# Tile stages written out without loops, in a two-layer transformer with attention to a context and mixtures of experts

## The chip, the cores and the metric

The kernel runs on 1 core of one Trainium2 chip. A core has five engines: TensorE (PE; its weight loads are listed apart as PEld), VectorE (DVE), ScalarE (ACT), GpSimd (POOL) and SyncE (SP), each with its own queue of instructions. They meet at semaphores. The metric is the device time of one execution in microseconds (us); the median over several runs counts. The profile also shows the clock that TensorE was granted, as a share of full speed (1.00 is 2.4 GHz, 0.50 is 1.2 GHz).

## The reference

The input x has 4 batches of 512 tokens with 256 channels; beside it stands a context of 4 x 64 rows with 128 channels. All is float32.

```
x = x + L0_xattn(layernorm(x), ctx)   # causal self-attention, 16 heads of 16
                                      # + attention to the context, 16 heads of 16; then a projection
x = x + L0_ffn(layernorm(x))          # 16 experts of 128, each token to 4 of them,
                                      # + one shared expert for all tokens
x = x + L1_xattn(layernorm(x), ctx)   # attention to the context, 16 heads of 64
x = x + L1_ffn(layernorm(x))          # 8 experts of 512, each token to 2 of them
```

An expert computes down(up(x) * silu(gate(x))). The first router takes sigmoid scores, keeps the two best of four groups and then the four best experts, with weights normed to 2.5; the second takes the two largest logits and their softmax.

## The kernel before, in words

The 2048 tokens are 16 tiles of 128 (4 tiles per batch). The stages follow one another: load and first norm (0 to 26 us), self-attention (26 to 314, written out instruction by instruction), preparation of the context's keys and values (314 to 325), the first cross-attention by tiles (`stage_tiles0`, 325 to 457), routing of the first mixture (457 to 501), its experts (`stage_experts`, 501 to 727), the second cross-attention (`stage_tiles1`, 727 to 943), routing (943 to 961) and experts of the second mixture (961 to 1231).

A mixture sorts the tokens by expert. Each expert's tokens fill whole tiles of 128, so that one tile needs one expert's weights. At most 79 such tiles can be needed in the first mixture ((2048 x 4 + 16 x 127) // 128) and 39 in the second ((2048 x 2 + 8 x 127) // 128). The class `MoE` rounds these to 80 and 40, so that with the 16 tiles of the shared expert the total is even. `SourceRows` makes one-hot tables over these tiles (line 1678 on GpSimd, 1700 on VectorE), from which TensorE works out which token stands in which place (`FROM`). GpSimd then gathers the rows of a tile by an indirect DMA (line 1786), TensorE transposes them (`el_x`, 1893), multiplies by gate and up (`el_gu`, 1880), ScalarE and VectorE form the hidden values (`el_hid`, 1976), TensorE transposes these (`el_h`, 1911) and multiplies by the down weights (`el_y`, 1902). In the first mixture SyncE stores the result, in the second GpSimd adds it to the sums by an indirect DMA (line 1806).

Every tile stage is a skewed pipeline. In turn j an engine works on tile j at the pipeline's entrance and on tiles j-1, j-2, ... at later steps; the depth is 4 in the first cross-attention, 5 in the second, 3 in the mixtures (6 for SyncE's stores). The helper `skewed` (line 843) writes out the first turns, then a loop (`Fori`) whose body holds several turns (2 or 4 in the cross-attentions, 8 in the mixtures), then the last turns. All engines of a stage use it, save GpSimd in the second cross-attention and the mixtures, which is written out. In the loops the tile number is a register: addresses, semaphore values and the head's compare and branch (line 863) are register instructions on each engine. With 16 tiles the cross-attentions write out turns 0 to 7, loop twice over four turns and write out the rest; the first mixture's 96 tiles write out 8 turns and loop 1 + 10 times over eight (a pause between lets the source of the rows change from the shared expert's order to the gathered one); the second's 40 tiles write out 8 and loop 4 times.

TensorE needs the number of a tile's expert in a register, since it is part of the weights' address. It loads it from a table in SBUF (`EID`, line 1857, a TENSOR_LOAD). In written-out turns it loads one number for the tile at gate and up and one for the tile at down; at the head of a loop's iteration one load fetches ten numbers (`fetch`), and the body's turns use those.

In the first cross-attention the values of a batch's context stand in `g.B0`. GpSimd copies them into a buffer `vals` at each batch's first tile (line 985, semaphore `s_vals`), and TensorE's products of probabilities and values (line 1067) read the copy.

Of the kernel before, what the change touches and what calls it, by code (L numbers as in the profile page):

```python
# [19 lines left out]
P = 128  # L20
B, T, C = 4, 512, 256
NT = B * T // P
TPB = T // P
# [3 lines left out]
D0 = C // H  # L27
# [815 lines left out]
def skewed(eng, n, depth, unroll, turn, pause_at=None, pause=None, begin=None):  # L843

    def items(q, s):
        return [(q * unroll + (s - d), (s - d) % unroll, q + (s - d) // unroll) for d in range(depth + 1)]

    def some(j):
        return [x if 0 <= x[0] < n else None for x in items(0, j)]
    peeled = max(depth + 2, unroll)
    peeled += (n - peeled) % unroll
    cut = peeled if pause_at is None else peeled + max(pause_at - peeled, 0) // unroll * unroll
    for j in range(peeled):
        if j == pause_at:
            pause()
        turn(some(j))

    def loop(start, stop):
        if stop > start:
            with eng.Fori(0, (stop - start) // unroll) as i:
                if begin:
                    begin(i * unroll + start)
                for u in range(unroll):
                    turn(items(i, start + u), *((u,) if begin else ()))
    loop(peeled, cut)
    if pause_at is not None and pause_at >= peeled:
        pause()  # L870
    loop(cut, n)
    for j in range(n, n + depth):
        turn(some(j))
# [56 lines left out]
def stage_tiles0(nc, g, wr):  # L930
# [3 lines left out]
    with ExitStack() as st:  # L934
        def sb(name, shape, dt=FP32):
            return st.enter_context(nc.sbuf_tensor("x0_" + name, shape, dt))
# [10 lines left out]
        vals = sb("vals", [P, PAIRS, 2 * D0])  # L947
# [7 lines left out]
        s_bq, s_vals = sem("bq"), sem("vals")  # L955
# [5 lines left out]
        D, U = 4, TPB  # L961
        with nc.Block() as block:
            @block.sync
            def _(sp):
                def turn(items):
                    t, r, _ = items[0]
                    first_row = t * P if isinstance(t, int) else sp.snap(t * P)
                    sp.wait_ge(s_xn, t + 1)
                    sp.dma_start(g.rows[MOE0.name][bass.ds(first_row, P), :], xn[:, r % 2, :]).then_inc(s_stored[r % 2], 16)
                skewed(sp, NT, 0, 2, turn)  # L970
                for k in range(2):
                    sp.wait_ge(s_stored[k], 16 * NT // 2)

            @block.gpsimd
            def _(pool):
                def turn(items):
                    new, _, pv, wp, _ = items
                    if pv:
                        t, r, b = pv
                        if after(t, 2):  # L980
                            pool.wait_ge(s_o, t - 1)
                        nc.gpsimd.tensor_copy(y[:, r % 2, :], g.Y[:, t, :]).then_inc(s_y, 1)
                        if r == 0:
                            pool.wait_ge(s_o, t)
                            nc.gpsimd.tensor_copy(vals[:, :, :], g.B0[:, b, :, :]).then_inc(s_vals, 1)
                    if new:
                        t, r, _ = new
                        nc.gpsimd.tensor_tensor(g.X[:, t, :], g.X[:, t, :], g.bias_rows[:, 2 * C:3 * C], ALU.add)\
                            .then_inc(s_bias, 1)
                    if wp:  # L990
                        t, r, _ = wp
                        norm.pool(pool, t, r % 2)
                    if new:
                        t, r, _ = new
                        pool.wait_ge(s_rd, t + 1)
                        softmax_scale(nc, ex, rden, s_nrm, r % 2)
                skewed(pool, NT, D, U, turn)

            @block.tensor
            def _(pe):  # L1000
                def turn(items):
# [52 lines left out]
                    if pv:  # L1054
                        t, r, b = pv
                        pe.wait_ge(s_y, t + 1)
                        pe.wait_ge(s_ye, t)

                        for c in range(CC):
                            nc.tensor.matmul(y_ps[:, c * P:(c + 1) * P], y[:, r % 2, c * P:(c + 1) * P], const(g, "ident"),  # L1060
                                             start=c == 0, stop=False, skip_group_check=True)
                        pe.wait_ge(s_ev, 2 * t + 2)
                        pe.wait_ge(s_vals, b + 1)
                        for a in range(PAIRS):
                            c, q = divmod(a, 4)
                            rows = slice(2 * D0 * q, 2 * D0 * (q + 1))
                            last = nc.tensor.matmul(y_ps[rows, c * P:(c + 1) * P], vals[:, a, :],
                                                    eT[:, r % 2, a, :], start=False, stop=True, skip_group_check=True)
                        last.then_inc(s_o, 1)
                skewed(pe, NT, D, U, turn)  # L1070

            @block.scalar
            def _(act):
# [44 lines left out]
                skewed(act, NT, D, U, turn)  # L1118

            @block.vector  # L1120
            def _(dve):
# [31 lines left out]
                skewed(dve, NT, D, U, turn)  # L1153


def stage_tiles1(nc, g, wr, weights):
# [5 lines left out]
    with ExitStack() as st:  # L1162
# [23 lines left out]
        D, U = 5, TPB  # L1186
        with nc.Block() as block:
            @block.sync
            def _(sp):
# [16 lines left out]
                skewed(sp, NT, D, U, turn)  # L1206
# [37 lines left out]
            def _(pe):  # L1244
# [53 lines left out]
                skewed(pe, NT, D, U, turn)  # L1298

            @block.scalar  # L1300
            def _(act):
# [28 lines left out]
                skewed(act, NT, D, U, turn)  # L1330

            @block.vector
            def _(dve):
# [60 lines left out]
                skewed(dve, NT, D, U, turn)  # L1394
# [341 lines left out]
def stage_experts(nc, g, m, weights, loads_of_weights, gate_first, out=None):  # L1736


    I, R, U = m.inter, 4, 8
    DEPTH = 3  # L1740
# [7 lines left out]
    with ExitStack() as st:  # L1748
# [28 lines left out]
        with nc.Block() as block:  # L1777
# [42 lines left out]
            def _(sp):  # L1820
# [25 lines left out]
            def _(pe):  # L1846
# [7 lines left out]
                loaded = {}  # L1854

# [6 lines left out]
                def fetch(first):  # L1862
                    for k, e in enumerate(experts(first - DEPTH, U + DEPTH - 1)):
                        loaded[k - DEPTH] = e

                def expert(item, u, lag):
                    return experts(item[0], 1)[0] if u is None else loaded[u - lag]

                def turn(items, u=None):
                    enter, mid, hidden, leave = items  # L1870
                    e_mid = expert(mid, u, 1) if mid else None
                    e_leave = expert(leave, u, DEPTH) if leave else None
# [41 lines left out]
                skewed(pe, N, DEPTH, U, turn, first, routed, begin=fetch)  # L1914

            @block.scalar
            def _(act):
# [28 lines left out]
                skewed(act, N, DEPTH, U, turn)  # L1946

            @block.vector
            def _(dve):
# [28 lines left out]
                skewed(dve, N, DEPTH, U, turn)  # L1978
# [136 lines left out]
```

## Time and profile before

| what | before |
|---|---|
| median of 3 runs | 1230.13 us (1226.92 to 1235.45) |
| the profiled execution's own time | 1232.65 us |
| its span | 1230.9 us |
| mean granted clock | 0.907 |
| PE busy | 967.5 us, 79% |
| PEld busy | 614.2 us, 50% |
| DVE busy | 584.9 us, 48% |
| POOL busy | 566.4 us, 46% |
| ACT busy | 432.5 us, 35% |

The span runs from the first to the last recorded instruction; the own time adds 1.75 us around it. A busy share is a mean over stages with different limits, so each stage is read by itself. A row's releaser ("<-") is the event that came last before the operation began; "issue" is a wait for nothing that the profile shows. Register instructions are not counted as busy; a row with a q behind the engine's name is of its queue.

### The profile page before, as it was taken

Reading aid. Unit: us, or ns where it says so; the run is one execution under the profiler, and the core shown is the slowest. Engines: PE = TensorE matmul, PEld = TensorE weight load, DVE = VectorE, ACT = ScalarE, POOL = GpSimd, SP = SyncE. Lnnn points to the kernel's source line nnn. Section 1 sums busy time; section 2 is a strip of 40 time slices with the busy share of each in tenths; the row PEclk is TensorE's granted clock in tenths of the full one; section 3 lists DMA queues with packets and bytes.
Section 4 is the critical chain, followed back from the end, with each engine's and each line's share of the span. In section 5 each row is a group of like instructions: output and inputs, shape, how many; then the busy total and the mean of one; then the engine's idle time right before and its main releaser. Section 6 shows DMA issues by size and latency. Waiting matters only on the chain. (4 is left out here: it accounts for less than half of the span.)

```text
span 1230.9 us, 17022 instructions
## 1 busy us (share of the span) xinstructions
PE 967.5 (79%) x4852; PEld 614.2 (50%) x4853; DVE 584.9 (48%) x1393; ACT 432.5 (35%) x979; POOL 566.4 (46%) x703
## 2 busy tenths in 40 slices
PE   2466888878589969589999956788884399999994
PEld 2223333433367756366666633555553156666662
DVE  5343455554477748822222226888783522322221
ACT  2123455556145447434444421221220122222221
POOL 0414444433145530504444437777741546566552
PEclk9768999989699988679999988999997599999998
DMA  4326133330100012024545444322213513322333
GB/s 154 96 71 215 53 80 87 85 82 3 38 10 23 18 55 109 17 83 131 134 129 130 131 136 135 109 86 79 72 43 128 195 31 48 49 43 44 50 40 89
DMA packets 61224, 101.84 MB, mean 83 GB/s; under 512 B 12176, under 2 KB 50000, under 8 KB 60496
## 3 DMA queue, kind: packets, MB, share of 16 engines
q1 hardware_dynamic: 45152, 71.23, 18.1%
q0 software_dynamic: 15872, 29.54, 12.2%
q8 instruction: 28, 0.46, 0.2%
q10 hardware_dynamic: 144, 0.38, 0.1%
q14 instruction: 28, 0.23, 0.1%
HBM read 70.44 MB, written 32.57 MB: 84 GB/s over the span
## 5 line engine op out<-in xcount | busy, mean ns | idle before, releaser
L1961 DVE COPY el_hT<-el_h 128x128 f32<-128x128 f32 (+1 forms) x136 | 55.7, 410 | 310.6 <-PE el_h L1911 310.6
L1786 POOL DMA_INDIRECT el_xg<-rows_l,FROM x120 | 115.2, 960 | 126.5 <-PE el_x L1893 112.8
L1880 PE MATMUL el_gu<-gate_up_sb_l,el_xT 128*128 x320 | 146.4, 601 | 1.8 <-ACT el_xT L1933 1.8
L1927 ACT ACTIVATE el_sil<-el_gu 128x128 f32<-128x128 f32 (+1 forms) x136 | 50.5, 371 | 229.3 <-PE el_gu L1880 229.3
L580 ACT ACTIVATE sa_pT<-sa_ps_unit 128x512 f32<-128x512 f32 (+1 forms) x176 | 91.8, 559 | 109.9 <-PE sa_ps_unit L463 109.7
L1880 PE MATMUL el_gu<-shared_weights,el_xT 128*128 x384 | 110.9, 412 | 11.1 <-issue 7.5
L331 POOL TENSOR_SCALAR_AFFINE_SELECT sa_pT<-sa_pT 128x256 f32<-128x256 f32 (+1 forms) x96 | 45.5, 482 | 133.4 <-ACT sa_pT L580 133.4
L638 DVE CUSTOM_DVE_ANT_0 sa_masked<-sa_ps_s,sa_mask 128x384 bf16<-128x384 f32 (+1 forms) x128 | 75.1, 620 | 39.8 <-PE sa_ps_s L448 39.8
L463 PE MATMUL sa_ps_unit<-sa_stack 99*128 99x512 bf16 (+3 forms) x256 | 64.5, 309 | 37.2 <-DMA sa_stack<-sa_mrow 36.9
L1880 PEld LDWEIGHTS el_gu<-shared_weights,el_xT 128*128 128x128 f32 x384 | 66.6, 193 | 49.1 <-issue 43.8
L1880 PEld LDWEIGHTS el_gu<-gate_up_sb_l,el_xT 128*128 128x128 f32 x320 | 58.5, 193 | 61.3 <-issue 61.3
L922 POOL TENSOR_TENSOR x_ex<-x_ex,x_rden 128x1024 f32<-128x1024 f32 x32 | 60.8, 1900 | 60.3 <-DVE x_rden L918 60.3
L1215 POOL DMA_INDIRECT x_got<-sorted_y_l,SLOT x64 | 65.5, 1023 | 30.0 <-POOLq L2059 14.9
L1902 PE MATMUL el_y<-shared_weights,el_hT 128*128 x320 | 75.9, 380 | 1.7 <-DVE el_hT L1961 1.7
L1806 POOL DMA_INDIRECT sums<-el_yg,INTO x40 | 64.6, 1615 | 27.2 <-issue 10.9
L448 PE MATMUL sa_ps_s<-sa_stack 96*128 96x128 bf16 (+3 forms) x256 | 68.9, 329 | 0.2
L1795 POOL DMA_INDIRECT el_wg<-weights_by_token,FROM x40 | 38.0, 949 | 67.1 <-DVE el_wcol L1970 65.8
L1288 PE MATMUL x_ps_o<-B,x_eT 128*128 128x256 f32 (+1 forms) x256 | 66.3, 419 | 0.0
L634 DVE TENSOR_REDUCE sa_mx<-sa_ps_s 128x2 f32<-128x512 f32 (+1 forms) x48 | 32.1, 689 | 69.4 <-PE sa_ps_s L448 69.4
L1902 PEld LDWEIGHTS el_y<-shared_weights,el_hT 128*128 128x128 f32 x320 | 57.8, 190 | 8.8 <-issue 2.7
L1272 PE MATMUL x_ps_sc<-A,x_cT 128*128 (+1 forms) x128 | 61.1, 623 | 0.9 <-ACT x_cT L1309 0.9
L463 PEld LDWEIGHTS sa_ps_unit<-sa_stack 99*128 99x128 bf16 x256 | 22.8, 99 | 77.7 <-DMA sa_stack<-sa_mrow 39.8
(235 smaller groups left out, 1923.1 us busy)
## 6 DMA issues: line engine op xcount, KB each, us to landing
sorted_y_l<-el_yg SPq DMA_DIRECT2D x96, 128.0 KB, 2.5
split_keys<-sa_parts SPq DMA_DIRECT2D x16, 384.0 KB, 2.5
sa_stack<-split_keys SPq DMA_DIRECT2D x32, 192.0 KB
shared_weights<-gate_up_l SPq DMA_DIRECT2D x1, 4352.0 KB, 13.9
sa_stack<-split_keys SPq DMA_DIRECT2D x32, 128.0 KB
rows_l<-x_xn SPq DMA_DIRECT2D x32, 128.0 KB, 1.7
shared_weights<-down_l SPq DMA_DIRECT2D x8, 512.0 KB, 3.9
down_sb_l<-down_l SPq DMA_DIRECT2D x1, 2176.0 KB, 8.6
```

The costliest lines, as they stand in the source:

```text
L448: last = nc.tensor.matmul(bank[:, h - lo, :], stack[:KEYS, k, QUERY, h, i * P:w], stack[:KEYS, k, KEY, h, :w], start=hi - lo == 1, stop=Tr ...
L463: last = nc.tensor.matmul(unit[n % 3][:, (h - lo) * w:(h - lo + 1) * w], stack[:, k, KEY, h, j * P:(j + 1) * P], stack[:, k, QUERY, h, j * ...
L580: nc.scalar.activation(pT[j][:, lo:hi, :], unit[n % 3][:, :(hi - lo) * w].rearrange("p (h t) -> p h t", h=hi - lo), ACT.Exp).then_inc(s_ex, 1)
L638: nc.vector.tensor_tensor_reduce(masked[:, n % 3, :w], s_ps[n % 3][:, :w], mask[:, T - w:], 1.0, NEG, ALU.add, ALU.max, mx[:, group % 2, i ...
L922: nc.gpsimd.tensor_tensor(ex[:, k, :, :], ex[:, k, :, :], rden[:, k, :].unsqueeze(2).broadcast_to([P, H, S]), ALU.mult)\
L1215: nc.gpsimd.indirect_dma_start(got[:, t % R, e, :], None, sorted_y, bass.IndirectOffsetOnAxis(ap=g.SLOT[:, t, e:e + 1], axis=0))\
L1272: last = nc.tensor.matmul(sc[:, n * T:(n + 1) * T], cT[:, r % 2, c, :], g.A1[:, c, b, n * T:(n + 1) * T], start=c == 0, stop=c == CC - 1)
L1288: last = nc.tensor.matmul(o_ps[:, :C], eT[:, r % 2, a, :], g.B1[:, b, a, :], start=a == 0, stop=a == PAIRS - 1)
L1786: nc.gpsimd.indirect_dma_start(xg[:, t % R, :], None, g.rows[m.name], bass.IndirectOffsetOnAxis(ap=g.FROM[:, t - first:t - first + 1], axi ...
L1806: nc.gpsimd.indirect_dma_start(g.sums, bass.IndirectOffsetOnAxis(ap=g.INTO[:, t:t + 1], axis=0), yg[:, t % R, :], None, compute_op=ALU.add ...
L1880: last = nc.tensor.matmul(gu_ps[r % 2][:, n:n + w], xT[:, r % 2, c, :], gate_up[:, e_mid, c, n:n + w], start=c == 0, stop=c == CC - 1)
L1902: last = nc.tensor.matmul(y_ps[r % 2][:, :C], hT[:, r % 2, j, :], down[:, e_leave, j, :], start=j == 0, stop=j == IC - 1)
```

## The change

`skewed` no longer makes loops: every engine's turns are written out, so tile numbers, buffers and semaphore values are constants. Its arguments for the unrolling go. `MoE.tiles` is the bound itself, 79 and 39. TensorE fetches the experts' numbers in groups of eight, at the turn in which the first tile of the group needs its number; the registers serve the product with gate and up, and two turns later the one with down. The copy of the values, its buffer and its semaphore go, and TensorE reads `g.B0`. SyncE's last wait counts how many tiles used each output buffer, as 95 and 39 are no multiples of 4. The load and norm stage keeps its loops.

```diff
@@ -39,8 +39,7 @@
     def __init__(self, name, experts, top, inter, dense):
         self.name, self.experts, self.top, self.inter = name, experts, top, inter
 
-        bound = (B * T * top + experts * (P - 1)) // P
-        self.tiles = bound + (bound + dense * NT) % 2
+        self.tiles = (B * T * top + experts * (P - 1)) // P
         self.dense = dense
         self.dense_tiles = dense * NT
         self.all_tiles = self.tiles + self.dense_tiles
@@ -840,37 +839,17 @@
                 n += 1
 
 
-def skewed(eng, n, depth, unroll, turn, pause_at=None, pause=None, begin=None):
-
-
-
-
-    def items(q, s):
-        return [(q * unroll + (s - d), (s - d) % unroll, q + (s - d) // unroll) for d in range(depth + 1)]
-
-    def some(j):
-        return [x if 0 <= x[0] < n else None for x in items(0, j)]
-    peeled = max(depth + 2, unroll)
-    peeled += (n - peeled) % unroll
-    cut = peeled if pause_at is None else peeled + max(pause_at - peeled, 0) // unroll * unroll
-    for j in range(peeled):
+def skewed(n, depth, turn, pause_at=None, pause=None):
+
+
+
+
+    def item(t):
+        return (t, t, t // TPB) if 0 <= t < n else None
+    for j in range(n + depth):
         if j == pause_at:
             pause()
-        turn(some(j))
-
-    def loop(start, stop):
-        if stop > start:
-            with eng.Fori(0, (stop - start) // unroll) as i:
-                if begin:
-                    begin(i * unroll + start)
-                for u in range(unroll):
-                    turn(items(i, start + u), *((u,) if begin else ()))
-    loop(peeled, cut)
-    if pause_at is not None and pause_at >= peeled:
-        pause()
-    loop(cut, n)
-    for j in range(n, n + depth):
-        turn(some(j))
+        turn([item(j - d) for d in range(depth + 1)])
...
@@ -980,9 +958,6 @@
                         if after(t, 2):
                             pool.wait_ge(s_o, t - 1)
                         nc.gpsimd.tensor_copy(y[:, r % 2, :], g.Y[:, t, :]).then_inc(s_y, 1)
-                        if r == 0:
-                            pool.wait_ge(s_o, t)
-                            nc.gpsimd.tensor_copy(vals[:, :, :], g.B0[:, b, :, :]).then_inc(s_vals, 1)
                     if new:
                         t, r, _ = new
                         nc.gpsimd.tensor_tensor(g.X[:, t, :], g.X[:, t, :], g.bias_rows[:, 2 * C:3 * C], ALU.add)\
...
@@ -1060,14 +1035,13 @@
                             nc.tensor.matmul(y_ps[:, c * P:(c + 1) * P], y[:, r % 2, c * P:(c + 1) * P], const(g, "ident"),
                                              start=c == 0, stop=False, skip_group_check=True)
                         pe.wait_ge(s_ev, 2 * t + 2)
-                        pe.wait_ge(s_vals, b + 1)
                         for a in range(PAIRS):
                             c, q = divmod(a, 4)
                             rows = slice(2 * D0 * q, 2 * D0 * (q + 1))
-                            last = nc.tensor.matmul(y_ps[rows, c * P:(c + 1) * P], vals[:, a, :],
+                            last = nc.tensor.matmul(y_ps[rows, c * P:(c + 1) * P], g.B0[:, b, a, :],
                                                     eT[:, r % 2, a, :], start=False, stop=True, skip_group_check=True)
                         last.then_inc(s_o, 1)
-                skewed(pe, NT, D, U, turn)
+                skewed(NT, D, turn)
 
             @block.scalar
             def _(act):
...
@@ -1834,9 +1808,9 @@
                         sp.wait_ge(s_ye, t + 1)
                         sp.dma_start(g.sorted_y[m.name][bass.ds(first_row, P), :], yg[:, r % R, :]).then_inc(s_out[r % R], 16)
                 if not add_up:
-                    skewed(sp, N, LAG, U, turn, first, routed)
+                    skewed(N, LAG, turn, first, routed)
                 for k in range(R):
-                    sp.wait_ge(s_out[k], 16 * (N // R))
+                    sp.wait_ge(s_out[k], 16 * len(range(k, N, R)))
                 if add_up:
                     sp.dma_start(out.rearrange("(a b) c -> a (b c)", a=P), g.sums[:B * T, :].rearrange("(a b) c -> a (b c)", a=P))\
                         .then_inc(s_final, 16)
...
                 loaded = {}
+                BATCH = 8
 
                 def experts(tile, n):
                     return nc.values_load_multi_w_load_instructions(
@@ -1859,17 +1834,16 @@
                         max_val=m.experts - 1 + m.dense,
                         skip_runtime_bounds_check_because="the routing makes them with a minimum against the last expert")[1]
 
-                def fetch(first):
-                    for k, e in enumerate(experts(first - DEPTH, U + DEPTH - 1)):
-                        loaded[k - DEPTH] = e
-
-                def expert(item, u, lag):
-                    return experts(item[0], 1)[0] if u is None else loaded[u - lag]
-
-                def turn(items, u=None):
+                def expert(t):
+                    if t not in loaded:
+                        batch = range(t, min(t + BATCH, N))
+                        loaded.update(zip(batch, experts(t, len(batch))))
+                    return loaded[t]
+
+                def turn(items):
...
                         last.then_inc(s_ht, 1)
-                skewed(pe, N, DEPTH, U, turn, first, routed, begin=fetch)
+                skewed(N, DEPTH, turn, first, routed)
 
             @block.scalar
             def _(act):
```

The other places where `skewed` is called change in the same way.

Two places where the instructions' order changes. First TensorE in the first mixture, where a loop's iteration begins before; the rows are line, instruction and tile (ISA stands for a further instruction of the queue, here on registers). Before:

```order
L1911 MATMUL el_h<-consts,el_hid 128x128
L863 REGISTER_ALU
L863 COMPARE_AND_BRANCH
L863 UNCONDITIONAL_BRANCH
L863 ISA
L1857 TENSOR_LOAD EID
L1880 ISA
L1880 MATMUL el_gu<-shared_weights,el_xT 128x256
```

Now, where a group of eight numbers is loaded:

```order
L1876 ISA
L1876 MATMUL el_y<-down_sb_l,el_hT 128x256
L1885 MATMUL el_h<-consts,el_hid 128x128
L1832 TENSOR_LOAD EID
L1854 ISA
L1854 MATMUL el_gu<-shared_weights,el_xT 128x256
```

The compare and the branches went, and the load stands straight between the hidden values' transpose and the next product; it fetches eight numbers, not ten. The address that depends on the expert's number is still worked out in registers.

Second VectorE in the second cross-attention, at the start of a turn, before:

```order
L896 BN_AGGR x_norm_mv<-x_norm_st 128x2
L1339 REGISTER_ALU
L1354 ISA
L1354 SCALAR_TENSOR_TENSOR X<-x_got,WK,X 128x256
L927 TENSOR_SCALAR x_xn<-x_norm_x,x_norm_mv,x_norm_rstd 128x256
L1350 ISA
```

Now:

```order
L875 BN_AGGR x_norm_mv<-x_norm_st 128x2
L1328 SCALAR_TENSOR_TENSOR X<-x_got,WK,X 128x256
L906 TENSOR_SCALAR x_xn<-x_norm_x,x_norm_mv,x_norm_rstd 128x256
L1328 SCALAR_TENSOR_TENSOR X<-x_got,WK,X 128x256 x2
L1328 SCALAR_TENSOR_TENSOR x_cnorm_x<-x_got,WK,X 128x256
```

The register instructions between the operations went; the operations and their order are the same.

## Rows read from the trace of the kernel before

**Rows 1.** Windows: length; busy us (count) of PE, PEld, DVE, ACT, POOL; PEclk; DMA.

```profile
382.00:437.00 55.00, 51.84 (x407) 39.45 (x400) 42.65 (x73) 28.06 (x64) 29.56 (x42) 1.00 0.06 20
...
537.00:727.00 190.00, 177.08 (x842) 128.07 (x840) 46.70 (x189) 92.52 (x282) 75.85 (x80) 1.00 0.48 128
...
805.00:877.00 72.00, 58.95 (x244) 40.83 (x242) 58.74 (x97) 16.94 (x31) 55.85 (x68) 0.93 0.26 79
...
976.00:1231.00 255.00, 236.03 (x878) 144.88 (x878) 63.98 (x160) 54.75 (x120) 138.70 (x117) 0.97 0.30 50
```

**Rows 2.** Chain of waits, second mixture: start us, us, engine, tile, line.

```profile
1011.20 3.44 PE el_gu L1880 x8
1014.86 1.73 PE el_y L1902 x8
1017.02 3.44 PE el_gu L1880 x8
```

**Rows 3.** Timeline of PE, first mixture: start us, us, operation; idle time before in brackets.

```profile
541.07 1.12 PE L1880 MATMUL el_gu<-shared_weights,el_xT 128*128 x4
...
542.97 1.12 PE L1880 MATMUL el_gu<-shared_weights,el_xT 128*128 x4
...
545.01 1.13 PE L1880 MATMUL el_gu<-shared_weights,el_xT 128*128 x4 [0.15 <-issue]
...
546.99 1.13 PE L1880 MATMUL el_gu<-shared_weights,el_xT 128*128 x4
```

**Rows 4.** Timeline of PE, a later loop head of the first mixture.

```profile
654.60 1.13 PE L1880 MATMUL el_gu<-shared_weights,el_xT 128*128 x4
...
657.26 1.13 PE L1880 MATMUL el_gu<-shared_weights,el_xT 128*128 x4 [0.77 <-issue]
...
659.24 1.12 PE L1880 MATMUL el_gu<-shared_weights,el_xT 128*128 x4
```

**Rows 5.** Waits of PE, first mixture: us in total, times, longest us.

```profile
PE el_gu L1880 <- issue: 7.5, 11, 0.8
```

**Rows 6.** Register loads of line 1857: all, first head, later head (ns min/median/max).

```profile
L1857 PEldq TENSOR_LOAD <-EID x47: 294/312/1489, 526.8 to 1210.5; - x47
...
L1857 PEldq TENSOR_LOAD <-EID x1: 1236/1236/1236, 543.6 to 543.6; - x1
...
L1857 PEldq TENSOR_LOAD <-EID x1: 1455/1455/1455, 655.6 to 655.6; - x1
```

**Rows 7.** Line 927 in second cross-attention, 768 to 806 and 807 to 905 us.

```profile
L927 DVE TENSOR_SCALAR x_xn<-x_norm_x,x_norm_mv,x_norm_rstd x3: 1989/1989/1992, 773.9 to 796.9; 128x256 f32<-128x256 f32 x3
...
L927 DVE TENSOR_SCALAR x_xn<-x_norm_x,x_norm_mv,x_norm_rstd x9: 1808/1990/1991, 808.3 to 903.5; 128x256 f32<-128x256 f32 x9
```

**Rows 8.** Timeline of DVE, a loop turn of the second cross-attention.

```profile
841.99 0.42 DVE L1392 TENSOR_TENSOR x_norm_x<-X,x_ps_o 128x256 f32<-128x256 f32 x1 [0.50 <-issue]
...
843.34 0.48 DVE L1354 SCALAR_TENSOR_TENSOR X<-x_got,WK,X 128x256 f32 x1 [0.18 <-issue]
```

**Rows 9.** Line 1130 in the first cross-attention, 358 to 383 and 383 to 440 us.

```profile
L1130 DVE TENSOR_TENSOR x_norm_x<-X,x_ps_w x4: 421/422/423, 358.3 to 378.6; 128x256 f32<-128x256 f32 x4
...
L1130 DVE TENSOR_TENSOR x_norm_x<-X,x_ps_w x8: 420/422/422, 385.7 to 433.9; 128x256 f32<-128x256 f32 x8
```

**Rows 10.** Line 1976 in the loop of the first mixture, 559 to 718 us.

```profile
L1976 DVE TENSOR_TENSOR el_hid<-el_sil,el_gu x79: 276/277/288, 560.5 to 717.0; 128x128 f32<-128x128 f32 x79
```

**Rows 11.** Line 985, the copy of the values.

```profile
L985 POOL COPY x_vals<-B x4: 400/400/401, 347.2 to 429.2; 128x256 f32<-128x256 f32 x2, 128x256 f32 x2
```

**Rows 12.** Line 1678, one-hot products on GpSimd.

```profile
L1678 POOL TENSOR_TENSOR el_at_tile<-el_at,consts x16: 832/1500/2169, 502.0 to 969.5; 128x640 bf16<-128x640 bf16 x8, 128x160 bf16<-128x160 bf16 x8
```

**Rows 13.** Page, costly groups: count, busy us, mean ns, idle before and releaser.

```profile
L1786 POOL DMA_INDIRECT el_xg<-rows_l,FROM x120 | 115.2, 960 | 126.5 <-PE el_x L1893 112.8
```

**Rows 14.** DMA queues, self-attention, 26 to 314 us: packets, MB, share of 16 engines.

```profile
q8 instruction: 11, 0.18, 0.3%
```

**Rows 15.** Waits of PE, self-attention, the list's first row.

```profile
PE sa_ps_unit L463 <- DMA sa_stack<-sa_mrow: 36.9, 7, 11.2
```

More of the change, by code:

```diff
@@ L946, in stage_tiles0 @@
         eT = sb("eT", [P, 2, PAIRS, P])
-        vals = sb("vals", [P, PAIRS, 2 * D0])
         y = sb("y", [P, 2, C])
@@ L969, in turn @@
                     sp.dma_start(g.rows[MOE0.name][bass.ds(first_row, P), :], xn[:, r % 2, :]).then_inc(s_stored[r % 2], 16)
-                skewed(sp, NT, 0, 2, turn)
+                skewed(NT, 0, turn)
                 for k in range(2):
@@ L1117, in turn @@
                             .then_inc(s_ye, 1)
-                skewed(act, NT, D, U, turn)
+                skewed(NT, D, turn)
             @block.vector
@@ L1152, in turn @@
                         softmax_sum(nc, dve, ex, den, rden, s_den, s_rd, t, r % 2)
-                skewed(dve, NT, D, U, turn)
+                skewed(NT, D, turn)
 def stage_tiles1(nc, g, wr, weights):
@@ L1205, in turn @@
                         sp.dma_start(g.sums[bass.ds(first_row, P), :], norm.x[:, r % 2, :]).then_inc(s_kept[r % 2], 16)
-                skewed(sp, NT, D, U, turn)
+                skewed(NT, D, turn)
                 for k in range(2):
@@ L1297, in turn @@
                         last.then_inc(s_lg, 1)
-                skewed(pe, NT, D, U, turn)
+                skewed(NT, D, turn)
             @block.scalar
@@ L1329, in turn @@
                         nc.scalar.activation(ex[:, r % 2, :, :], ex[:, r % 2, :, :], ACT.Exp).then_inc(s_ex, 1)
-                skewed(act, NT, D, U, turn)
+                skewed(NT, D, turn)
             @block.vector
@@ L1393, in turn @@
                         norm.vector(dve, t, r % 2, s_x)
-                skewed(dve, NT, D, U, turn)
+                skewed(NT, D, turn)
 def stage_route(nc, g, m, layer, weights, prepare=None):
@@ L1736, in stage_experts @@
 def stage_experts(nc, g, m, weights, loads_of_weights, gate_first, out=None):
-    I, R, U = m.inter, 4, 8
+    I, R = m.inter, 4
     DEPTH = 3
@@ L1860, in experts @@
                         skip_runtime_bounds_check_because="the routing makes them with a minimum against the last expert")[1]
-                def fetch(first):
-                    for k, e in enumerate(experts(first - DEPTH, U + DEPTH - 1)):
-                        loaded[k - DEPTH] = e
-                def expert(item, u, lag):
-                    return experts(item[0], 1)[0] if u is None else loaded[u - lag]
-                def turn(items, u=None):
+                def expert(t):
[4 more added lines that the diff above has]
+                def turn(items):
                     enter, mid, hidden, leave = items
-                    e_mid = expert(mid, u, 1) if mid else None
-                    e_leave = expert(leave, u, DEPTH) if leave else None
+                    e_mid = expert(mid[0]) if mid else None
+                    e_leave = expert(leave[0]) if leave else None
                     if mid:
@@ L1945, in turn @@
                             nc.scalar.activation(yg[:, r % R, :], y_ps[r % 2][:, :C], ACT.Copy).then_inc(s_ye, 1)
-                skewed(act, N, DEPTH, U, turn)
+                skewed(N, DEPTH, turn)
             @block.vector
@@ L1977, in turn @@
                             .then_inc(s_hid, 1)
-                skewed(dve, N, DEPTH, U, turn)
+                skewed(N, DEPTH, turn)
 def build(nc, d, out):
```

8 lines of the change are left out of this document (4 added, 4 removed).

## The prediction, made before the changed kernel ran

> **What bounds the kernel now.** I read the stages first, then in each stage the engine that never rests, then what stops that engine at the heads of the loops. The table by stage [rows 1] has one row for each of the four stretches that the change rewrites. In the first cross-attention (382 to 437 us) TensorE is busy 51.84 of 55.00 us; in the first mixture (537 to 727) 177.08 of 190.00, at a granted clock of 1.00 (2.4 GHz); in the second cross-attention (805 to 877) no engine is full: VectorE 58.74 and TensorE 58.95 of 72.00; in the second mixture (976 to 1231) TensorE has 236.03 of 255.00.
>
> The chain of waits through the second mixture is TensorE alone: its gate-and-up product starts at 1011.20 and again at 1017.02 [rows 2], so 5.82 us a tile, and the list goes on so through the loop's heads. There is no pause to win there.
>
> The first mixture is not so even. Two written-out tiles start at 541.07 and 542.97, 1.90 us apart; then the first loop begins, where the next product starts 2.04 later with a wait of 0.15 put down to "issue", and the one after it 1.98 later [rows 3]. At the head of a later iteration the distance is 657.26 - 654.60 = 2.66 us, with a wait of 0.77, and the next 1.98 [rows 4]. The list of TensorE's waits adds these up: 7.5 us in 11 waits [rows 5]. What TensorE waits for is its own queue's register load of ten expert numbers, which the profile does not show as a releaser: one such load takes 1.236 us at 543.6 and 1.455 at 655.6, against 0.294 to 0.312 for one number [rows 6]. At the first head it begins 0.63 us after the product at 542.97, at the later one 1.0 after the product at 654.60, since registers and branch come first.
>
> In the second cross-attention the repeating VectorE operation of a turn recurs every (796.9 - 773.9)/2 = 11.50 us while the turns are written out, and every (903.5 - 808.3)/8 = 11.90 us in the loop [rows 7]. The loop's surplus shows as idle time called "issue" ahead of operations that had none before: 0.50 and 0.18 us [rows 8]. In the first cross-attention the same reading gives (378.6 - 358.3)/3 = 6.77 us written out, and (433.9 - 378.6)/8 = 6.91 in the loop [rows 9].
>
> **The change part by part.** The sum is made against the profiled execution's 1232.65 us; the median of the three runs is 1230.13, 2.5 lower, and the forecast is moved by that.
>
> *One routed tile less in the first mixture.* A tile's steady distance is 1.90 us [rows 3]: **-1.9**. No routed token needs it, and the stage's end moves by it whatever ends it.
>
> *One tile less in the second mixture.* **-5.8** [rows 2], on TensorE's unbroken chain. The gathers and the final adds of that tile go with it, off the path.
>
> *Loop heads of the first mixture.* Over the loop, 79 tiles take 717.0 - 560.5 = 156.5 us, 78 distances of 2.006 [rows 10]; at 1.904 they would take 148.5, so 8.0 us belong to the heads there. The first head adds 0.15 and 0.08, so **-8.2** in all; the 7.5 us of waits [rows 5] and eleven times the 0.08 by which the next tile is late give 8.4, the same thing. What replaces them is a load of eight numbers every eighth turn, at the first head's place but with no registers or branch ahead of it. From one number (0.30) and ten (1.236) a number is worth 0.104 us, so eight take 1.03; from the slowest ten (1.455) 0.128 and so 1.20. At the first head the product came 0.17 us after the load's end, and was due at 542.97 + 1.90 = 544.87, so a load that starts at 543.6 may last 1.10. Eight numbers fit with 0.07 to spare or miss by 0.10. I take nothing, as the first head is the nearer row (no branch there); the upper end is 12 loads x (0.10 + 0.08) = 2.2 us given back.
>
> *Loop heads of the second mixture.* Its loads lie under a product of 3.44 us [rows 2], and so do eight numbers. Zero.
>
> *Loop turns of the second cross-attention.* Eight turns at 11.50 in place of 11.90: **-3.2**. Between 1.4 (if only the 0.18 ahead of the sum goes in each turn) and 5.4 (if 0.50 and 0.18 go in all eight) [rows 8]; the two paces are measured over whole turns, so I take theirs. VectorE's turn stays the limit: the order of its operations is the same, with the register work gone.
>
> *Loop turns of the first cross-attention.* Eight turns, 0.14 each: **-1.2**; the lower end is nothing, if the pace of 6.77 was that of the start.
>
> *The copy of the values.* Four copies of 0.400 us on GpSimd [rows 11], one in each fourth turn. GpSimd is busy 29.56 of 55.00 us in that stretch [rows 1], and the turn is TensorE's; the product that waited for the copy now reads the same values where they were. Zero. Were that cover gone, the four would be worth 1.6.
>
> *Shorter one-hot tables.* Of the 16 products on GpSimd the eight wide ones (640 elements, 8 x 80 tiles) take up to 2169 ns and the eight narrow ones (160, 4 x 40 tiles) from 832 [rows 12], so (2169 - 832)/480 = 2.8 ns an element. With 79 and 39 tiles they are 8 and 4 elements shorter: 8 x 8 x 2.8 and 8 x 4 x 2.8 ns, together **-0.3**, on the path between routing and the first tile. VectorE's comparisons shrink beside them.
>
> Sum: 1.9 + 5.8 + 8.2 + 3.2 + 1.2 + 0.3 = 20.6 us. The profiled execution would be 1212.0, the median 1209.5. I forecast 1210 us.
>
> **The rivals.** *The loads still stop TensorE.* If a load of eight starts as late as at the later heads (1.0 us after the product before), it ends 2.03 to 2.20 after it, and with 0.17 more the next product is 0.30 to 0.47 late, with the 0.08 of the tile behind it 0.38 to 0.55; over 12 loads 4.6 to 6.6. Time: 1214 to 1216. For it: only a branch was taken away, and the room at the first head was short by 0.13. Against: that head is the very order the change has everywhere. Chance 0.12. The Trainium skill's page "Runtime: NRT & Kernel Launch", section "Instruction fetch mechanics", sets a register load at about 200 ns a register, bulk or not, which would make eight of them 1.6 us, 0.5 over the room, and the time by that about 1217. This case's trace disagrees with that price: ten took 1.236 and 1.455 [rows 6].
>
> *The gathers need the pauses.* In the first mixture the gathers and stores could be the true pace, so that without pauses 2.0 us a tile remains, by waits on rows that have not landed. All of the 8.0 would stay: 1217.5. For it: each tile brings a gather and a store, in the stretch with the densest work on TensorE. Against: GpSimd, which issues the gathers, was idle 112.8 us waiting for TensorE to free the buffer [rows 13], and seven of eight tiles already ran at 1.90. Chance 0.06.
>
> *The straight code must be fetched, and shows.* This one ends on the other side. The loops' code was fetched once or twice; written out, every turn is new. In the self-attention, written out already, TensorE's 1393 products brought 11 blocks of instructions [rows 14], 127 products a block; the two mixtures hold 842 + 878 products, and the cross-attentions' stretches 407 in about 8 and 244 in about 6 of 16 turns [rows 1], so some 1460 more: 3180, or 25 blocks at most. The 11 blocks took 0.3% of 16 engines over 288 us, 13.8 us, so 1.26 us a block [rows 14]. If each stopped TensorE for that long, 31.5 us, and the time would be 1241; it decides for slower from 0.82 us a block on (20.6/25). Against: in the self-attention TensorE's list of waits names no "issue" at all, and begins with a DMA that brings data [rows 15]. Chance 0.05. By the same page and section of the Trainium skill the sequencer fetches the following block while it executes this one and mostly hides it, while a taken branch out of the window stalls; the self-attention agrees with the first half, and nothing here singles out the second.
>
> **How the numbers follow.** Forecast 0.77, that is 1206 to 1214 with the bounds above (2.2 given back and the cross-attentions at their lower ends above; 1.2 more from the second cross-attention and the noise of the median below). The range reaches to the loads and the gathers above, 1219, and to 1203 below, as runs of this kernel lie up to 5 us apart; it leaves out the fetch case and little else. One per cent is 12.3 us, about what can be told from no change: faster means below 1217.8. The forecast and most of the load rival lie there: 0.84. Within 1%: part of the load rival, the gathers, and the fetch case up to its break-even and a little beyond: 0.13. Slower by over 1%: the fetch case with other engines' blocks on top: 0.03.
>
> **What would show it.** In the profile after: the gate-and-up product of the first mixture every 1.90 us without a wait for "issue" (if some 12 of them remain, the loads did it; if the waits name a gather or a store, the gathers did); 95 tiles from first to last in about 181 us; 5.82 us a tile in the second mixture, one fewer; a VectorE turn of 11.5 us through the whole of the second cross-attention, and 6.8 in the first; the copy gone and no one later for it; more instruction blocks, and no wait for "issue" on TensorE where they land. The prediction is wrong if a turn's pace in the cross-attentions was set by something that the loop only went along with, or if a written-out stage waits at places that the loops did not have.

## The result: a gain of 0.7%, 8.7 us where 20.6 were forecast

| | before | changed |
|---|---|---|
| median | 1231.06 us (10 runs) | 1222.39 us (1219.11 to 1227.24, 10 runs) |
| ratio | | 0.9931, 95% interval 0.9909 to 0.9953 |
| span of the profiled execution | 1230.9 us | 1224.2 us |

The kernel is faster, clear of its interval, but within 1% and outside the forecast range of 1203 to 1219. A repeat in a later set of runs gave 0.9937 (0.9916 to 0.9957).

First the same windows as [rows 1], of the changed kernel (length; busy us and count of PE, PEld, DVE, ACT, POOL; granted clock; DMA share; GB/s), whose stages lie up to 7 us earlier towards the end:

```profile
382.00:437.00 55.00, 51.74 (x404) 39.48 (x403) 42.51 (x73) 28.10 (x66) 28.95 (x40) 1.00 0.06 20
537.00:727.00 190.00, 173.81 (x828) 125.62 (x825) 45.19 (x185) 91.14 (x277) 74.93 (x79) 1.00 0.42 127
805.00:877.00 72.00, 56.71 (x257) 39.31 (x257) 59.40 (x102) 19.16 (x34) 57.27 (x70) 1.00 0.27 80
976.00:1231.00 255.00, 229.63 (x856) 140.66 (x854) 59.89 (x156) 52.21 (x116) 133.93 (x113) 0.96 0.28 49
```

TensorE's busy time in the first mixture fell from 177.08 to 173.81 us, and yet that stage did not get shorter. TensorE's timeline at the second group of expert numbers, to be held against [rows 3] and [rows 4] (start us, us, operation, idle time before it in brackets):

```profile
541.72 1.12 PE L1854 MATMUL el_gu<-shared_weights,el_xT 128*128 x4
...
543.63 1.12 PE L1854 MATMUL el_gu<-shared_weights,el_xT 128*128 x4
...
546.73 1.13 PE L1854 MATMUL el_gu<-shared_weights,el_xT 128*128 x4 [1.22 <-issue]
...
548.63 1.13 PE L1854 MATMUL el_gu<-shared_weights,el_xT 128*128 x4
...
550.54 1.13 PE L1854 MATMUL el_gu<-shared_weights,el_xT 128*128 x4
```

Tiles still follow at 1.90 us, but the product whose number comes with a new group starts 3.10 us after the one before, after a wait of 1.22. The waits of TensorE from 520 to 740 us (us in total, times, longest), where [rows 5] had 7.5 us in 11:

```profile
PE el_gu L1854 <- issue: 13.5, 12, 1.6
```

The product itself (ns min/median/max, first and last start in us), and the loads of the first and of the second mixture, which answer to [rows 6]:

```profile
L1854 PE MATMUL el_gu<-shared_weights,el_xT x380: 379/379/792, 526.4 to 721.8; 128*128 x190
...
L1832 PEldq TENSOR_LOAD <-EID x12: 1922/2221/2236, 524.2 to 707.6; - x12
...
L1832 PEldq TENSOR_LOAD <-EID x5: 1697/1932/1936, 973.3 to 1157.8; - x5
```

The loads that I had put at 1.03 to 1.20 us take 2.2 us in the first mixture and 1.9 in the second. Eight numbers take longer than ten did before (1.236 and 1.455). Four instants split the spans of the profiled executions without remainder (all in us; the column for single loads is the changed kernel with its numbers loaded one by one, told below):

| stretch | before | changed | changed, single loads | forecast change |
|---|---|---|---|---|
| start to the first gate-and-up product | 528.1 | 526.4 | 525.8 | -1.4 |
| first mixture, first to last such product | 193.2 | 195.4 | 183.2 | -10.1 |
| to the second mixture's first | 254.7 | 253.6 | 250.5 | -3.3 |
| second mixture, first to last | 230.1 | 224.3 | 224.3 | -5.8 |
| to the end | 24.8 | 24.5 | 24.6 | 0 |
| span | 1230.9 | 1224.2 | 1208.4 | -20.6 |

The second mixture gave its 5.8 us to the last tenth. The first mixture, with one tile less and no loops, got 2.2 us longer, which is 12.3 away from the forecast. That is most of the miss.

### The profile page after: what moved, and what is told of

Read it like the earlier page. It is cut to its first block and busy times, and to the rows that moved or that the text cites. A ratio compares the mean times of both kernels' runs of the same rounds, so it can differ in the third digit from the quotient of the medians.

```text
span 1224.2 us, 15571 instructions
## 1 busy us (share of the span) xinstructions
PE 954.0 (78%) x4821; PEld 605.0 (49%) x4821; DVE 578.7 (47%) x1387; ACT 429.9 (35%) x973; POOL 559.0 (46%) x695
## 5 line engine op out<-in xcount | busy, mean ns | idle before, releaser
L1854 PE MATMUL el_gu<-gate_up_sb_l,el_xT 128*128 x312 | 142.8, 601 | 2.7 <-issue 1.5
L1854 PE MATMUL el_gu<-shared_weights,el_xT 128*128 x380 | 109.7, 412 | 15.9 <-issue 13.5
L462 PE MATMUL sa_ps_unit<-sa_stack 99*128 99x512 bf16 (+3 forms) x256 | 65.1, 311 | 36.3 <-DMA sa_stack<-sa_mrow 35.9
L1246 PE MATMUL x_ps_sc<-A,x_cT 128*128 128x512 f32 x128 | 63.6, 643 | 0.9 <-ACT x_cT L1283 0.9
L1950 DVE TENSOR_TENSOR el_hid<-el_sil,el_gu 128x128 f32<-128x128 f32 (+1 forms) x134 | 53.2, 397 | 17.0 <-ACT el_sil L1901 16.3
```

What stands on the lines that cost most here:

```text
L462: last = nc.tensor.matmul(unit[n % 3][:, (h - lo) * w:(h - lo + 1) * w], stack[:, k, KEY, h, j * P:(j + 1) * P], stack[:, k, QUERY, h, j * ...
L1246: last = nc.tensor.matmul(sc[:, n * T:(n + 1) * T], cT[:, r % 2, c, :], g.A1[:, c, b, n * T:(n + 1) * T], start=c == 0, stop=c == CC - 1)
L1854: last = nc.tensor.matmul(gu_ps[r % 2][:, n:n + w], xT[:, r % 2, c, :], gate_up[:, e_mid, c, n:n + w], start=c == 0, stop=c == CC - 1)
```

## The experiments

**What makes a group's load slow.** The table of numbers stands behind three spare words (`EID_PAD`). A loop's head fetched ten numbers from three tiles before its first, so from word 8k of the table; the change fetches eight from word 8k + 3. My theory after the result was that the word at which a group starts sets its price. The rival, which the prediction's sum had used, was a price per number.

Four spare words in the changed kernel:

```diff
-EID_PAD = 3
+EID_PAD = 4
```

> The changed kernel with three spare numbers ahead of the experts' table made four, so that each group of eight starts at word 8k+4 and no longer at 8k+3. Theory 1 (a load that starts at an odd word is paid number by number, 8 x 0.275 = 2.2 us; one that starts at an even word is paid in pairs, as the ten of the kernel before took 1.45, which is 5 x 0.29): eight take 4 x 0.29 = 1.16 us in the first mixture, the 12 waits of 1.0 to 1.2 us ahead of the gate-and-up product shrink to 0.2 at most, and the time falls by 11 to 14 us, to about 1210. Rival, a load costs by the register however it starts (the ten were quick for another reason, the loop's address in a register): the load stays at 2.2 us and the time at 1222.

Two spare words (`EID_PAD = 2`) in the changed kernel:

> The changed kernel with two spare numbers ahead of the table: groups of eight start at word 8k+2, a multiple of 8 bytes but not of 16. Theory 1 with pairs: 1.16 us a load, as with four spare numbers. If the grain were four numbers (16 bytes), the load would take longer than with four spare numbers, some 1.4 to 1.5 us, and leave waits of about 0.4 us in the first mixture. Rival of cost by register alone: 2.2 us and 1222 us.

Four spare words in the kernel before, so that its loop heads start at word 8k + 1:

> The kernel before with four spare numbers ahead of the table in place of three: the loop heads' loads of ten numbers then start at an odd word. Theory 1: they take 10 x 0.275 = 2.75 us in the first mixture (1.45 before), 1.3 us more at each of 11 heads, and the time rises by 12 to 15 us to about 1245. Rival of cost by register alone or of the loop's address: the loads stay at 1.45 us and the time at 1231.

Measured:

| kernel | start of a group | median us | ratio to before | 95% interval |
|---|---|---|---|---|
| changed, 4 spare words | 8k + 4, eight numbers | 1213.58 | 0.9835 | 0.9802 to 0.9869 |
| changed, 2 spare words | 8k + 2, eight numbers | 1225.20 | 0.9917 | 0.9888 to 0.9945 |
| before, 4 spare words | 8k + 1, ten numbers | 1256.44 | 1.0188 | 1.0148 to 1.0229 |

The loads in the first mixture (in the kernel before, its loop's heads from 550 us on) are one line of each kernel's trace: ns min/median/max, first and last start. First the changed kernel with four spare words, where TensorE's list of waits from 520 to 740 us no longer names "issue":

```profile
L1832 PEldq TENSOR_LOAD <-EID x12: 588/597/1287, 524.6 to 695.6; - x12
```

With two:

```profile
L1832 PEldq TENSOR_LOAD <-EID x12: 1916/2209/2237, 526.2 to 708.8; - x12
```

The kernel before with four, and the waits it brought TensorE from 520 to 760 us:

```profile
L1857 PEldq TENSOR_LOAD <-EID x10: 2826/3103/3125, 556.1 to 721.4; - x10
```

```profile
PE el_gu L1880 <- issue: 26.5, 11, 2.5
```

The start decides. But the grain is not a pair, as I had written: at word 8k + 2 nothing is gained (2209 ns), and at 8k + 4 eight numbers take 597 ns, half of what pairs would. These times fit one rule: a load that starts at a multiple of four words of the table (16 bytes) takes four numbers at a time, about 0.3 us a step, and one that starts at any other word tried takes each number alone, 0.28 to 0.31 us each in this mixture. It stays so to the load's end, although a start at 8k + 2 reaches a multiple of four after two numbers. The rule also reads the ten of before: two fours and two single ones, four steps, 1.24 to 1.49. A group of seven at the end of an aligned table has one four and three single ones, four steps: 1287 ns, the longest in that row.

In the kernel before, moved by one word, the heads' ten single steps took 3.1 us and TensorE's waits grew from 7.5 to 26.5 us. It lost 1.9%, more than the 1.1% that I had expected: a step took 0.31 rather than 0.275 us, and the stage grew from 193.2 to 217.9 us, 5.7 more than these waits did. The trace shows where those went. After five of these long waits TensorE ran at half clock; one such place (granted clock 0.69 in 578 to 580 us and 0.50 in the next two, where the kernel before had 1.00 from 550 to 700 us):

```profile
577.32 1.13 PE L1880 MATMUL el_gu<-shared_weights,el_xT 128*128 x4 [2.50 <-issue]
...
579.31 2.06 PE L1880 MATMUL el_gu<-shared_weights,el_xT 128*128 x4
```

From such a head to the next took 18.96 to 19.14 us (four times; the fifth is the last head), from the others 17.53 to 17.81. At 1.2 to 1.3 us each, by my estimate, the five make up the 5.7. The changed kernel, with waits of 0.8 to 1.3 us, kept 1.00 from 537 to 722 us.

**The same price by two ways.** If that is the rule, sixteen numbers from an aligned start cost what four cost from another: four steps. Groups of sixteen with four spare words:

```diff
-EID_PAD = 3
+EID_PAD = 4
...
-                BATCH = 8
+                BATCH = 16
```

> The changed kernel with four spare numbers ahead of the table and groups of sixteen in place of eight. If a load that starts at a multiple of four words is paid by fours at 0.295 us, sixteen numbers take 4 x 0.295 = 1.18 us, half of what eight at an odd start took (2.2), and TensorE is late by 0.1 to 0.2 us at 6 places of the first mixture. If the quick load of eight came from something that ends at eight numbers, sixteen take 2.4 us or more and TensorE waits 1.3 us at each place.

Groups of four with the three spare words of the change (`BATCH = 4`):

> The changed kernel with three spare numbers as it has, but groups of four. Every group starts at word 4k+3, so each number is paid alone: 4 x 0.275 to 0.295 = 1.1 to 1.2 us a load, as long as sixteen at a start that is a multiple of four. By the prediction's room of 1.10 us TensorE is late by 0 to 0.2 us at each of 24 loads, 1 to 4 us in all in the first mixture. If the start doesn't matter and a load of four is one read, 0.3 us and no wait.

Each ran once (1211.14 and 1213.36 us), so only their traces are read. The loads and TensorE's waits from 520 to 740 us, first of sixteen aligned numbers:

```profile
L1832 PEldq TENSOR_LOAD <-EID x6: 1297/1391/1913, 522.9 to 679.1; - x6
...
PE el_gu L1854 <- issue: 1.6, 5, 0.7
```

Of four that start at an odd word:

```profile
L1832 PEldq TENSOR_LOAD <-EID x24: 992/1270/1329, 523.6 to 704.6; - x24
...
PE el_gu L1854 <- issue: 1.0, 3, 0.4
```

The last group of the aligned run has fifteen numbers, three fours and three single ones, six steps: 1913 ns. Four steps took 1.39 and 1.27 us, near each other though one brings four times the numbers. Neither ends at 1.18; a step is 0.32 to 0.35 in this stretch, 0.25 to 0.28 in the second mixture. These loads also try the prediction's room of 1.10 us: at 1.27 us the list names 3 waits of 24, 1.0 us in all, and the stage ran 2.3 us longer than with single loads (185.5 against 183.2), 0.1 for each load. So the room was read rightly; what I put into it was wrong.

**Are the loads the whole miss?** Single numbers in the changed kernel (`BATCH = 1`):

> The changed kernel with groups of one number: each tile's number is loaded by itself in the turn of its gate-and-up product, 0.30 us each. If the groups' loads are the whole miss, no wait for issue stays ahead of the gate-and-up product in the first mixture, tiles follow at 1.90 us throughout, and the time falls by 13 to 15 us to 1208. If something else in the written-out code slows the first mixture, waits stay and the time falls by less than 10 us.

Median 1210.95 us, ratio 0.9811 (0.9772 to 0.9850). Its loads and TensorE's waits from 530 to 727 us:

```profile
L1832 PEldq TENSOR_LOAD <-EID x95: 296/301/485, 524.6 to 706.9; - x95
...
PE el_y L1876 <- DVE el_hT L1935: 0.9, 2, 0.5
PE el_gu L1854 <- ACT el_xT L1907: 0.3, 1, 0.3
```

No wait for "issue" is left, tiles follow at 1.90 us from 540.60 on, and the first mixture's products run from 525.8 to 709.0 us, 183.2. The prediction's own terms bring the 193.2 of before to 183.1, so nothing else in the written-out code slows the first mixture. The forecast of 1210 us lies within 1 us of this kernel's time.

The best of both, one aligned read for four numbers (four spare words, `BATCH = 4`), in one set with the changed kernel:

> The changed kernel itself once more, as the measure for the run of the same call that loads aligned groups of four: 1222 us, 0.993 of the kernel before, with twelve waits of 1.0 to 1.2 us ahead of the gate-and-up product in the first mixture.

> The changed kernel with four spare numbers ahead of the experts' table and groups of four, so that each load is one read of four aligned numbers. Theory: 0.3 us a load, no wait for issue in the first mixture, tiles at 1.90 us throughout, and 11 to 13 us less than the changed kernel: about 1210, 0.982 of the kernel before. If a read of 16 bytes were not one read, the load would take 0.6 us or more, still with no wait. A time above 1216 would say that the loads are not the whole of what the change lost.

The changed kernel: 1225.59 us, 0.9937 (0.9916 to 0.9957). Aligned fours: 1211.79 us, 0.9824 (0.9802 to 0.9846), 13.8 us less and clear of the changed kernel's interval. It loads 24 times in the first mixture, and no wait for "issue" is left there:

```profile
L1832 PEldq TENSOR_LOAD <-EID x24: 328/331/985, 524.1 to 702.9; - x24
```

Single loads and aligned fours can't be told apart by time; both are faster than either kernel.

**The cross-attentions alone.** The kernel before with these two stages written out, the mixtures untouched:

```diff
+def straight(n, depth, turn):
+    def item(t):
+        return (t, t % TPB, t // TPB) if 0 <= t < n else None
+    for j in range(n + depth):
+        turn([item(j - d) for d in range(depth + 1)])
...
-                skewed(dve, NT, D, U, turn)
+                straight(NT, D, turn)
```

> The kernel before with the two cross-attentions alone written out; the mixtures keep their loops, their 80 and 40 tiles and their loads, and the copy of the values stays. If the prediction's terms for the cross-attentions hold, turns come at 6.79 us in the first (6.91 in its loop) and at about 11.4 to 11.5 on the mean in the second (11.90 in its loop), the two stages get 1.2 and 3.2 us shorter, and the time falls by about 4.4 us, to 1228 or so. If the loops only went along with another limit, the paces stay at 6.9 and 11.9 and the time at 1232.

Median 1224.45 us, ratio 0.9943 (0.9923 to 0.9962), so 4.7 to 9.5 us; the forecast 4.4 lies just below. The two paces in its trace, which answer to [rows 7] and [rows 9]: the VectorE operation of the second cross-attention from 765 to 900 us, and the sum of the first:

```profile
L934 DVE TENSOR_SCALAR x_xn<-x_norm_x,x_norm_mv,x_norm_rstd x12: 1987/1990/1993, 770.9 to 896.1; 128x256 f32<-128x256 f32 x12
...
L1137 DVE TENSOR_TENSOR x_norm_x<-X,x_ps_w x16: 420/422/423, 351.0 to 450.6; 128x256 f32<-128x256 f32 x16
```

The second has 11 distances of 11.38 us in 896.1 - 770.9, where the loop had 11.90. In the first, the sums run from 351.0 to 450.6, 99.6 us against 100.7. The second cross-attention's operation ran 162.6 us from first to last against 167.0, so this stage gave 4.4 rather than 3.2.

**The tile counts.** Single loads with 80 and 40 tiles again:

```diff
-        self.tiles = (B * T * top + experts * (P - 1)) // P
+        bound = (B * T * top + experts * (P - 1)) // P
+        self.tiles = bound + (bound + dense * NT) % 2
```

> The changed kernel with experts' numbers loaded one by one (the run before at 1210.95) and the tile counts rounded again, to 80 and 40. If a tile is worth its steady distance, 1.90 and 5.82 us, the time rises by 7.7 us against that run, to about 1218.5: the first mixture's gate-and-up products run from first to last 185.1 us (183.20 there), the second's 230.1 (224.29). If the last tile hid under the stores or the adds of the end, less than half of it is seen.

Median 1218.72 us, ratio 0.9901 (0.9871 to 0.9930), against 1210.95 with 79 and 39. Gate-and-up products of the first and second mixture (first and last start, us):

```profile
L1855 PE MATMUL el_gu<-shared_weights,el_xT x384: 379/379/791, 525.3 to 710.6; 128*128 x192
...
L1855 PE MATMUL el_gu<-gate_up_sb_l,el_xT x320: 592/592/1217, 962.8 to 1193.0; 128*128 x160
```

185.3 and 230.2 us, 2.1 and 5.9 more than with 79 and 39: a tile is worth its steady distance, and none of it hid at the end. I go by these stretches, as the two medians come from two sets of runs (before: 1231.46 and 1233.05). This run also gives the loops of the first mixture alone: against the cross-attentions' run, which kept them (193.1 us from first to last), it is 7.8 us shorter with the same tiles; the forecast was 8.2.

**The copy of the values**, put back into the kernel with single loads:

> The changed kernel with numbers loaded one by one, and with the copy of the context's values into its own buffer, with its semaphore, put back into the first cross-attention. If the copy is hidden as the prediction has it, the turns stay at 6.79 us, at the batches' first tiles too. If it held the product of probabilities and values back, each fourth turn is 0.1 to 0.4 us longer and the stage up to 1.6 us.

One run, 1210.06 us; the turns stayed at 6.78 to 6.80 us up to the last, with no longer one at a batch's first tile. The row of the sums in the first cross-attention (its last turn is the long one told below):

```profile
L1109 DVE TENSOR_TENSOR x_norm_x<-X,x_ps_w x16: 420/421/423, 348.2 to 449.2; 128x256 f32<-128x256 f32 x16
```

## Why the prediction was wrong, by its own steps

- **Loop heads of the first mixture: the step that failed.** That the heads cost 8.2 us held (7.8), and that TensorE's queue is stopped by the load held. The term for what replaces them failed: "eight take 1.03" to 1.20 us was 2.2. I worked out a price per number from a load of one and a load of ten; but the ten were four steps, two of fours and two of single numbers. The change's groups start three words further on and take eight steps. With the prediction's own room of 1.10 us each is about 1.1 late: 12 waits, the mixture's first load among them, 13.5 us, where I had set 0, and 2.2 at most.
- **The rival of the loads came true in its place, not by its reason.** The loads still stop TensorE, at 12 places, at twice the rival's price (I gave it 4.6 to 6.6 us, by a load that starts 1.0 us after the product before it). It had 0.12. But the load starts 0.5 to 0.8 us after that product (544.4 after 543.63, 560.6 after 560.07); what makes it late is its length. The sentence that dismissed the 200 ns a register of the Trainium skill's page "Runtime: NRT & Kernel Launch" ("Instruction fetch mechanics") leaned on loads of another start, and that page has such a load read from HBM (section "Terms"), where these read SBUF: away from a multiple of four words this case shows 240 to 320 ns a number, above the page's figure, and 75 ns at such a start (597/8). By the page's figure the time was 1217, nearer than mine.
- **First load of a mixture.** I took it for free. It stands ahead of the first tile with nothing to hide it: it begins at 524.2 us and takes 2.1, in the second mixture 1.9, where a single number takes 0.3 to 0.5, and so the first product comes 1.0 and 0.9 us later behind the transpose than with single loads. It is the longest of the first mixture's 12 waits, 1.6 us; the second mixture has one wait of 1.5.
- **Tiles: held.** 2.1 and 5.9 us measured alone against 1.9 and 5.8. The loop heads of the second mixture, put at zero, held too: its stretch fell by the tile's 5.8 us alone.
- **Second cross-attention: right in kind, a little small.** 3.4 us in the changed kernel (163.6 against 167.0 from first to last), 4.4 alone. In the changed kernel some turns come in pairs of 13.29 and 9.84, 0.4 us over two of 11.36: VectorE then waits for a gather that lands late, 3.5 us in 4 waits from 800 to 902 us, where it had 0.4 in one before. That the faster turn uncovers this wait is my reading; no run tried it. Runs with no such pair took 162.6 to 163.0 us from first to last, runs with one to four pairs 163.1 to 165.2.
- **First cross-attention: held, then hidden by the clock.** All its turns went to 6.79. But the drain turn took 8.73 us where it had been 7.44, so the sums run 101.0 us against 100.7. TensorE's granted clock there is 0.58 in 440 to 443 us and 0.50 in the next three (before: 1.00 and 0.75), after the same pause of 1.7 us. Other runs of nearly the same code show 7.31 to 7.46 or 8.61 to 8.74, the longer ones with the change's loads and with others. It is worth 1.3 us and I can't say what sets it. The first products of the second cross-attention likewise ran longer at half clock (6.48 us against 5.24 for the same eight). This is why the stretch between the mixtures got only 1.1 us shorter of the 3.3 forecast: the way into the second cross-attention, to the operation of [rows 7] of its first tile, took 35.9 us against 34.2, and the way out of it to the second mixture's first product 0.8 us more, with that mixture's first load in it.
- **Copy of the values: zero held**; one-hot tables: from first to last comparison 19.30 us against 19.45 and 7.34 against 7.41, together 0.2 of the 0.3.
- **Gathers that need the pauses: fell.** With single loads 1.90 us a tile holds and no wait for a row is listed in the first mixture.
- **Code that must be fetched: fell.** The changed kernel brought 41 blocks (28 before) in the queue that the prediction read as TensorE's, 6 of them between 537 and 700 us, and with single loads no wait for "issue" stands anywhere on TensorE from 320 to 1225 us. The page's row:

```profile
q8 instruction: 41, 0.67, 0.2%
```

- **Slips in the working.** The bounds above the forecast add up to 1214.7 us, not 1214; the runs before lay 8.5 us apart, not 5; at a head two of eight distances were longer than 1.90 (2.66 and 1.98), so six tiles of eight ran at 1.90; and "95 tiles in about 181 us" is 2 below the 183.1 of the prediction's own terms. None of them changes the sum.

## What to carry to other kernels

Where an engine's queue loads numbers into registers in a tight stage, look at where in its table the group starts before you price it: eight numbers from a multiple of 16 bytes cost about a quarter here of what they cost from another word (0.6 against 2.2 us). A duration divided by a count is a rate only if each element is paid alone; two group sizes, or two starts, tell that. And when a loop's head goes, ask what the head also did (here its load began at the number of three tiles earlier, and by that at an aligned word): the code that takes its place may not keep that.

## What the runs showed of the hardware

A register load of TensorE's queue from SBUF takes about 0.30 us for one 32-bit number, 0.33 for four from a multiple of 16 bytes, 0.59 for eight, 1.1 to 1.4 for sixteen; from the other starts tried it takes 0.24 to 0.32 us for each number (eight at word 8k + 2 or 8k + 3: 1.9 to 2.2 us; ten at 8k + 1: 2.4 to 3.1; four at 4k + 3: 1.0 to 1.3). These words are counted from the table's start. The steps are shorter in the second mixture than in the first (1.93 against 2.21 us for eight); what makes them so wasn't tried. In the first mixture TensorE's waits of 2.2 to 2.5 us for a load were followed by half clock in five of ten cases, its waits of 0.8 to 1.3 us in none of eleven.
